# Local attention layers: the order of projections, transposes and FFN pieces within a slot

## What was changed

TensorE's `project` is split in two: `project_qk` now opens the slot, ahead of `turn_qk` (the transposes of the step two back), and `project_v` stays behind it. Three FFN pieces (`shift_x`, `turn_xn`, `first_values`) move from before the Wo product to the end of their slots. ScalarE takes the squares, ahead of the copies of the transposed queries and keys. The ring's one skipped bank per pass moves from before the values to before the Wo product of slot 0. The addition of epsilon to the variance goes from VectorE to GpSimd.

```diff
--- before.py
+++ after.py
@@ -889,7 +889,7 @@
             oT = sb(st, "b_oT", [P, 4, P])
             st6 = sb(st, "b_st6", [P, LT, 6])
             mv = sb(st, "b_mv", [P, LT, 2])
-            fvar, frstd = sb(st, "b_fvar", [P, LT]), sb(st, "b_frstd", [P, LT])
+            eps, fvar, frstd = (sb(st, n, [P, LT]) for n in ("b_eps", "b_fvar", "b_frstd"))
             xn = sb(st, "b_xn", [P, LT, D])
             xnT = sb(st, "b_xnT", [P, S])
             gel = sb(st, "b_gel", [P, 3, S])
@@ -934,7 +934,7 @@
                 return [f if valid(part, f[1]) else None for f in fills]
 
 
-            NR, SKIP = 3, (0, 2)
+            NR, SKIP = 3, (0, 5)
             ring_at = {part: {} for part in SLOTS}
             ring_count = {part: [0] * NR for part in SLOTS}
             for part in SLOTS:
@@ -982,6 +982,7 @@
                     nc.gpsimd.memset(kT[:, :, 0:WIN], 0.0)
 
                     nc.gpsimd.memset(hid[:, 2, :], 1.0)
+                    nc.gpsimd.memset(eps[:, :], EPS)
 
                 @block.vector
                 def _(dve):
@@ -1133,6 +1134,8 @@
                                                 ALU.mult).then_inc(qk_done, 1)
 
                     def deviations(f):
+                        pool.wait_ge(mv_done, LT * (f + 1))
+                        nc.gpsimd.tensor_tensor(fvar[:, :], mv[:, :, 1], eps[:, :], ALU.add).then_inc(var_done, 1)
                         pool.wait_ge(var_done, f + 1)
                         nc.gpsimd.tensor_tensor(frstd[:, :], fvar[:, :], neghalf[:, 0:LT], ALU.pow).then_inc(rstd_done, 1)
 
@@ -1204,38 +1207,38 @@
                                     ident[:, :])
                             last.then_inc(full, 1)
 
-                    def project(part, n, s, m, before, new_layer):
-
-                        hg, t = s % SEQ // 2, s % 2
-                        ts = slice(t * P, (t + 1) * P)
+                    def by_high(r, s, i, new_layer):
+                        hg, ts = s % SEQ // 2, slice(s % 2 * P, s % 2 * P + P)
+                        if new_layer is not None and s % 2 == 0:
+
+                            pe.wait_ge(w_low, new_layer * 6 + (3 * hg + i + 1))
+                        nc.tensor.matmul(r, xT_hi[:, ts], w_hi[:, piece(hg, i)], start=True, stop=False)
+                        nc.tensor.matmul(r, xT_hi[:, ts], w_lo[:, piece(hg, i)], start=False, stop=False)
+
+                    def by_low(r, s, i):
+                        hg, ts = s % SEQ // 2, slice(s % 2 * P, s % 2 * P + P)
+                        return nc.tensor.matmul(r, xT_lo[:, ts], w_hi[:, piece(hg, i)], start=False, stop=True)
+
+                    def project_qk(part, n, s, m, before, new_layer):
                         seq = n + s // SEQ
-
-                        def by_high(r, i):
-                            if new_layer is not None and t == 0:
-
-                                pe.wait_ge(w_low, new_layer * 6 + (3 * hg + i + 1))
-                            nc.tensor.matmul(r, xT_hi[:, ts], w_hi[:, piece(hg, i)], start=True, stop=False)
-                            nc.tensor.matmul(r, xT_hi[:, ts], w_lo[:, piece(hg, i)], start=False, stop=False)
-
-                        def by_low(r, i):
-                            return nc.tensor.matmul(r, xT_lo[:, ts], w_hi[:, piece(hg, i)], start=False, stop=True)
-
 
                         if s % SEQ == 0:
                             pe.wait_ge(hi_done, seq + 1)
 
                         if before:
                             pe.wait_ge(t_done, m - 1)
-                        by_high(bank[1], 0)
+                        by_high(bank[1], s, 0, new_layer)
 
                         if s % SEQ == 0:
                             pe.wait_ge(lo_done, seq + 1)
-                        by_low(bank[1], 0)
-                        by_high(bank[0], 1)
-                        by_low(bank[0], 1).then_inc(qk_full, 1)
+                        by_low(bank[1], s, 0)
+                        by_high(bank[0], s, 1, new_layer)
+                        by_low(bank[0], s, 1).then_inc(qk_full, 1)
+
+                    def project_v(part, n, s, new_layer):
                         r, full = room(part, n, ("v", s))
-                        by_high(r, 2)
-                        by_low(r, 2).then_inc(full, 1)
+                        by_high(r, s, 2, new_layer)
+                        by_low(r, s, 2).then_inc(full, 1)
 
                     def turn_probs(part, n, s, m):
 
@@ -1359,10 +1362,12 @@
                             m = n * SEQ + j + 1
                             if part == "first" and j == -SEQ:
                                 turn_x(0)
+                            if ok(j + 4):
+                                project_qk(part, n, j + 4, m + 4, ok(j + 3), new_layer)
                             if ok(j + 2):
                                 turn_qk(part, n, j + 2, m + 2)
                             if ok(j + 4):
-                                project(part, n, j + 4, m + 4, ok(j + 3), new_layer)
+                                project_v(part, n, j + 4, new_layer)
                             if j == 0 and output:
                                 ffn_output(n - 2)
                             if j == 2 and ffn:
@@ -1373,14 +1378,8 @@
                                 turn_probs(part, n, j + 1, m + 1)
                             if ok(j + 2):
                                 scores(part, n, j + 2)
-                            if j == 0 and ffn:
-                                shift_x("loop", f, before(b))
-                            if j == 1 and ffn:
-                                turn_xn(f)
                             if j == 2 and ffn:
                                 last_gate_and_value(f)
-                            if j == 3 and ffn:
-                                first_values(f)
                             if ok(j + 1):
                                 r = outputs_wait(part, n, j + 1)
                             if ok(j):
@@ -1391,6 +1390,12 @@
                                 turn_x(n + (j + 5) // SEQ)
                             if ok(j + 1):
                                 outputs(j + 1, r)
+                            if j == 0 and ffn:
+                                shift_x("loop", f, before(b))
+                            if j == 1 and ffn:
+                                turn_xn(f)
+                            if j == 3 and ffn:
+                                first_values(f)
 
                     def before(b):
 
@@ -1500,12 +1505,13 @@
                             m = n * SEQ + j + 1
                             if part == "first" and j == -SEQ:
                                 turned_x(0)
-                            if ok(j + 2):
-                                turned_qk(part, n, j + 2)
                             if ok(j + 1):
                                 exps(j + 1, m + 1)
                             if ok(j + 4):
                                 squares(m + 4, before=ok(j + 3))
+                            if ok(j + 2):
+                                turned_qk(part, n, j + 2)
+                            if ok(j + 4):
                                 values(part, n, j + 4, m + 4)
                             if j == 2 and ffn:
                                 gated(f, 0)
@@ -1652,8 +1658,6 @@
                         nc.vector.memset(pause[:, :], 0.0)
                         for t in range(LT):
                             nc.vector.bn_aggr(mv[:, t, :], st6[:, t, :]).then_inc(mv_done, 1)
-                        dve.wait_ge(mv_done, LT * (f + 1))
-                        nc.vector.tensor_scalar(fvar[:, :], mv[:, :, 1], EPS, None, ALU.add).then_inc(var_done, 1)
 
                     def scale_x(f):
                         dve.wait_ge(rstd_done, f + 1)
```

## The computation

```python
def attn_layer(x, Wqkv, qs, ksc, Wo):            # 16 heads of 64, window 32
    q, k, v = split_heads(x @ Wqkv)
    q = l2norm(q) * qs
    k = l2norm(k) * ksc
    q = q * cos * scale + rotate_half(q) * sin * scale
    k = k * cos * inv + rotate_half(k) * sin * inv
    return local_attention(q, k, v) @ Wo          # softmax over own and previous window
def ffn_layer(x, g, bln, W1, b1, W2, b2):
    xn = (x - mu) / jnp.sqrt(var + 1e-05) * g + bln
    a, gate = jnp.split(xn @ W1 + b1, 2, -1)
    return a * gelu(gate) @ W2 + b2
for i in range(6):
    x = attn_layer(shift_tokens(x), ...) + x
    x = ffn_layer(shift_tokens(x), ...) + x
```

## Baseline

| what | value |
|---|---|
| time, median of 3 | 7585.92 us (7581.52 to 7586.22) |
| profiled execution | 7590.46 us, span 7588.7 us |
| PE busy | 5813.3 us (77%) |
| DVE busy | 4389.1 us (58%) |
| ACT busy | 3017.8 us (40%) |
| POOL busy | 3165.3 us (42%) |
| mean granted clock of PE | 0.913 |

### One profiled run, no edit

The page is one execution under the profiler, slowest core; times in us unless marked ns, Lnnn a source line. Parts: engine busy times, 40 slices in busy tenths (PEclk is TensorE's granted clock), DMA queues, the critical chain, the costliest instruction groups (busy, mean ns, idle before and its releaser), DMA issues. The chain is left out here.

```text
span 7588.7 us, 203718 instructions
## 1 busy us (share of the span) xinstructions
PE 5813.3 (77%) x81072; PEld 4835.6 (64%) x81072; DVE 4389.1 (58%) x8609; ACT 3017.8 (40%) x5433; POOL 3165.3 (42%) x1495
## 2 busy tenths in 40 slices
PE   6999999967777677777777777777777777768867
PEld 5888888856666566565656566555566555645546
DVE  4666666656556556655566565555656565644443
ACT  1222222224444344443444444444444444436641
POOL 0000000016556555555555555555555555522210
PEclk9999999989999899988999899988998899979987
DMA  1000000012111211111111211111111111100000
GB/s 30 1 1 1 1 1 1 1 36 58 40 42 42 56 42 42 41 46 52 41 41 42 56 41 41 42 46 50 42 42 43 47 40 42 41 6 0 0 4 11
DMA packets 362821, 237.93 MB, mean 31 GB/s; under 512 B 146822, under 2 KB 358548, under 8 KB 361628
## 3 DMA queue, kind: packets, MB, share of 16 engines
q1 hardware_dynamic: 360044, 230.80, 12.4%
q10 hardware_dynamic: 2480, 3.09, 0.2%
HBM read 24.64 MB, written 4.21 MB: 4 GB/s over the span
## 5 line engine op out<-in xcount | busy, mean ns | idle before, releaser
L1126 POOL TENSOR_TENSOR b_rnorm<-b_ss,neghalf 128x16 f32<-128x16 f32 x384 | 1117.6, 2910 | 1156.3 <-DVE b_ss L1608 1155.7
L1122 POOL TENSOR_TENSOR b_rot<-b_t 128x1024 f32<-128x1024 f32 x384 | 901.3, 2347 | 884.3 <-DVE b_t L1597 884.3
L1201 PE MATMUL psum<-ident,b_qk 128*128 128x128 f32 x3072 | 528.9, 298 | 566.6 <-DVEq L1642 475.8
L1595 DVE TENSOR_TENSOR b_t<-psum,b_cosg 128x1024 f32<-128x1024 f32 x384 | 469.0, 1221 | 774.9 <-ACT b_sq L1457 761.5
L1201 PEld LDWEIGHTS psum<-ident,b_qk 128*128 128x128 f32 x3072 | 341.9, 147 | 702.0 <-DVEq L1642 566.5
L1131 POOL TENSOR_TENSOR b_qk<-b_rot,b_rnorm 128x1024 f32<-128x1024 f32 x384 | 732.4, 1907 | 55.4 <-POOL b_rnorm L1126 0.5
L341 POOL TENSOR_TENSOR a_k_diag<-a_k_parts,a_head_rows 128x1024 fp32r<-128x1024 f32 x64 | 121.0, 1893 | 1332.7 <-PE psum L446 1324.5
L1447 ACT COPY b_qTs<-psum 128x512 f32<-128x512 f32 x384 | 224.7, 585 | 1121.8 <-PE psum L1201 1121.7
L1625 DVE TENSOR_TENSOR X<-psum,X 128x128 f32 (+1 forms) x384 | 112.0, 292 | 964.6 <-PE psum L1302 964.6
L1327 PE MATMUL psum<-b_xnT,b_w 128*128 128x256 f32 (+1 forms) x1152 | 395.6, 476 | 343.1 <-DVE b_hid L1669 296.5
L1302 PEld LDWEIGHTS psum<-b_wo,b_oT 128*128 128x128 f32 x3072 | 525.6, 253 | 97.9 <-issue 76.2
(11 more groups left out here) (231 smaller groups left out, 13206.5 us busy)
## 6 DMA issues: line engine op xcount, KB each, us to landing
b_v_win<-b_v SPq DMA_DIRECT2D x2304, 65.0 KB, 2.1
b_v_win<-b_v SPq DMA_DIRECT2D x1152, 32.5 KB, 1.9
xcur<-X SPq DMA_DIRECT2D x96, 128.0 KB, 2.0
b_wqkv<-in_L_ffn_Wqkv_dram SPq DMA_DIRECT2D x6, 1536.0 KB, 6.2
oa<-XR SPq DMA_DIRECT2D x512, 4.0 KB, 1.4
b_wo<-in_L_ffn_Wo_dram SPq DMA_DIRECT2D x12, 256.0 KB, 3.0
out_dram<-X SPq DMA_DIRECT2D x4, 512.0 KB, 3.2
b_w<-in_L_ffn_W_dram SPq DMA_DIRECT2D x6, 341.0 KB
```

The lines of the kernel that those rows point to most:

```text
L1122: nc.gpsimd.tensor_tensor(rot[:, i, :, :], t1[:, i, :, :], t2[:, i, :, :], ALU.add).then_inc(rot_done, 1)
L1126: nc.gpsimd.tensor_tensor(rnorm[:, i, :], ss[:, i, :], neghalf[:, :], ALU.pow).then_inc(rn_done, 1)
L1201: last = nc.tensor.transpose(r[:, p * P:(p + 1) * P], qk[:, s % 2, a * 8 + 2 * p:a * 8 + 2 * p + 2, :].rearrange("p h d -> p (h d)"), iden ...
L1595: nc.vector.tensor_tensor(t14, x4, tab(cosg, slice(0, BD), BD), ALU.mult)
```

## Expected

TensorE's order of work was taken as the bound in the local layers; 6.5 + 2.4 less 1.2 us gives 7.7 us a pass, 740 us over 96 passes: 7586 - 740 = 6846, predicted as 6850 us, range 6600 to 7130.

## Timing with the edit

Change in run time: -17.4%.

The kernel after takes 6266.69 us (6264.23 to 6267.18) against 7583.72 us (medians of four), a ratio of 0.8264 (95% interval 0.8249 to 0.8278): 1317 us less.

What follows compares the result with a forecast made beforehand.

Steps and rivals of the forecast that it cites:

- TensorE's order is the spine: Merged local layers: TensorE, busy 74% of 400 us, sets the pace and idles in named waits; VectorE and GpSimd have room.
- The FFN waits: TensorE's waits before three FFN pieces, 7.3 us a pass; moving the pieces behind the output products takes 6.5 us away.
- Half of the wait for the outputs' bank: Wait before the key transposes, 4.9 us a pass; only 2.4 us goes, as the values need the second output bank.
- 1.2 us a pass of new waits: Waits that the new order adds, about 1.2 us a pass, set against the gains.
- The two waits that the prediction named: Statistics behind the later shift, and copies of queries and keys behind the squares; together about 1.2 us.
- The busy time stays as it is: No stated term; the forecast said the change takes no arithmetic away and counted only waits.
- The epsilon addition lies on slack: Epsilon addition moved to GpSimd: said to lie on GpSimd's slack, with no time in the sum.
- Layer boundaries and the stages outside keep their time: Outside the passes of the local layers: no change in time expected.
- The way to a slower kernel: Early squares delay query and key copies, scores and softmax 1.02 us a slot, giving 7978 us; chance of slower 0.03.

## Review

### Why the prediction had the right side and missed the size

The main cause of the 1317 us is that TensorE's order of work no longer stops it for VectorE, and that without those stops its clock stays up. TensorE's idle time fell from 14.2 to 3.1 us a pass, its busy time from 38.0 to 34.9 us; with 96 passes that is 1063 + 298 = 1361 us, near the measured 1317 (over the whole stage a pass fell by 13.8 us, a little less than the 14.2 us of the stretches read). The forecast had 6.5 + 2.4 - 1.2 = 7.7 us a pass, all of it idle time. Moving the three FFN pieces to the ends of the slots alone took 850 us off. Putting queries and keys first alone took 634 us off, and 331 us on top of the FFN move; the two together gave 1181 us. The skipped bank and epsilon gave the last 142 us.

- *TensorE's order is the spine, and its named waits are the time to be had.* Right. Before, the four waits for VectorE were 12.1 of 14.2 us of idle time a pass; after, about 0.6 us of them is left.
- *The FFN waits give 6.5 of 7.3 us.* Right, and a little low. With this move alone 7.1 us of them went (12.0 us for X and the normalised rows are left over 69.75 passes); idle time fell by 5.9 us, as 1.9 us of new waits for the probabilities' copy came in front of the Wo product.
- *Half of the wait for the outputs' bank, 2.4 of 4.9 us, stays, as the values wait for the second bank.* Wrong. This is the first term mis-sized: 0.5 us stays, and 4.3 us went in place of 2.4. The rows that the prediction read are of slot 0, where VectorE is done with the second bank 3.1 us behind the output products. Six projections (1.4 us) and the eight transposes of queries and keys (1.03 us) stand ahead of the values, 2.4 us in all, so at that slot's rate 0.6 us would be left in each of four slots, near the 2.4 us of the forecast. But behind those of slots 1 and 2 the bank is free after 2.2 and 2.4 us, and no wait is left. With queries and keys first alone 0.9 us stayed; the FFN pieces at the ends of three slots cover more.
- *1.2 us a pass of new waits.* The number came out by luck. 1.2 us stand in front of the Wo product, 0.2 of them from before, and where an engine ends them it is ScalarE with the copy of the probabilities. The two waits that the prediction named are hardly there: 0.8 us in 71 passes for the copy of the queries, and none for the statistics among the longest.
- *The busy time stays as it is.* Wrong. This was not said but lay in the sum, and it is the term that was left out: TensorE's clock. Behind a wait of 2.88 us the clock was at 1.2 GHz and the Wo product took 2.07 us, against 1.06 us at 2.4 GHz. The timeline that the prediction rested on had both levels in its Wo products. The change gave back 3.1 us of busy time a pass, 298 us. The FFN pieces' move alone was enough for it: the clock was 0.99 with it. With the old order and unused matmuls in the waits the kernel took 7389.45 us, 200 us less than before, at a clock of 0.99 in place of 0.91; so that much of it is shown for the clock by itself.
- *The epsilon addition lies on slack.* Wrong. With it alone put back on VectorE the changed kernel takes 6394.73 us, 128 us more. An instruction of two elements holds VectorE for a median of 1.80 us, as it begins while GpSimd multiplies queries and keys by their norms (1.90 us) and ends only with it; on GpSimd it takes 0.19 us. VectorE was 77% busy over the stage, near the 72% forecast, yet this one instruction lay on the path. The Trainium skill, page "SBUF — State Buffer", section "Who interferes with whom", has VectorE and GpSimd share one pair of ports, held for a whole instruction, and names tensor_scalar as one that can take it; by that rule VectorE blocks to the end of GpSimd's product, and the trace agrees to 0.02 us.
- *The ring's skipped bank had no term.* With it alone put back the kernel takes 6314.92 us, 48 us more: the values of slot 0 then wait 0.86 us for the copy of the queries, which the change had put behind the squares. Each detail alone is worth 128 and 48 us, the two together 142.
- *Layer boundaries and the stages outside keep their time.* Right: 1309.5 of the 1317 us lie between the first and the last of the 96 passes, and the wait at a layer's start is at most 8.9 us, in place of 9.4.
- *The way to a slower kernel, that the early squares push scores and softmax back by 1.02 us a slot.* It did not come: scores hold no place among TensorE's waits. The only trace of it is the wait for the queries' copy, and the moved bank takes that away.

The two moves overlap by 634 + 850 - 1181 = 303 us. About half of that is the clock: putting queries and keys first saved 1.1 us of busy time a pass alone, but on top of the FFN move, which had raised the clock to 0.99, busy time was 0.4 us longer (34.7 and 35.1 us). The rest is idle time, of which it saved 5.4 us a pass alone and 8.3 - 4.5 = 3.8 us on top.

### What to carry to other kernels

Where TensorE stops again and again in a loop, look at the granted clock behind each stop. If it is at the lower level there, as here behind a stop of 2.88 us, price the stop twice: the wait itself, and the work behind it at half clock; a row of the same matmul at either level gives the second price. When work is put ahead of a wait, count all that then stands in front of it as cover, and read the wait in every slot of the loop, not in one. Look for instructions whose time does not fit their size on a loaded engine: here 128 us hung on two elements.

### What the runs showed of the hardware that was not expected

- Some 144 small unused matmuls a pass (8725 counted in 60.75 passes) made the kernel 200 us faster, by keeping the granted clock at 0.99 instead of 0.91.
- A VectorE TENSOR_SCALAR of 128x2 elements took 169 ns at the shortest and 1802 ns in the median: 92 of 96 ended 0.02 to 0.03 us behind the GpSimd TENSOR_TENSOR during which they began. The same two elements on GpSimd took 194 ns.
